# Second cross-attention: the value products of two score steps stand together at every second step

## The edit

In `batch` on TensorE, `weigh` no longer runs once in every step. In odd steps it runs for the steps s - 3 and s - 2, one right behind the other; in even steps it doesn't run.

```diff
                     score(b, u, s)
                     for i in units[first:first + 1]:
                         do(b, 1 - u, i)
-                    if s >= LAG:
-                        weigh(b, u, s - LAG)
-                    elif tail:
-                        weigh(b - 1, 1 - u, NS - LAG + s)
+                    for back in range(LAG + 1, LAG - 1, -1) if s % 2 else ():
+                        if s >= back:
+                            weigh(b, u, s - back)
+                        elif tail:
+                            weigh(b - 1, 1 - u, NS + s - back)
                     for i in units[first + 1:]:
                         do(b, 1 - u, i)
```

## The computation

```python
q = jnp.einsum('btf,hfd->bhtd', x_to, Wq) + bq[None, :, None, :]
k = jnp.einsum('bsf,hfd->bhsd', x_from, Wk) + bk[None, :, None, :]
v = jnp.einsum('bsf,hfd->bhsd', x_from, Wv) + bv[None, :, None, :]
scores = jnp.einsum('bhtd,bhsd->bhts', q, k) / jnp.sqrt(jnp.float32(DH))
attn = jax.nn.softmax(scores, axis=-1)
out = jnp.einsum('bhts,bhsd->bhtd', attn, v)
...
x = _layernorm(x + _L1_xattn_ref(x, ctx_1024, ...), axis=-1)
```

## Where the time went without the edit

| | |
|---|---|
| Time, median of 3 runs | 2690.88 us (2688.66 to 2692.64) |
| Profiled execution, its own time | 2690.65 us |
| Its span | 2688.9 us |
| TensorE matmul busy | 2544.2 us, 95% |
| TensorE weight loads busy | 1805.1 us, 67% |
| VectorE busy | 1683.0 us, 63% |
| ScalarE busy | 1346.2 us, 50% |
| GpSimd busy | 953.8 us, 35% |
| Value products of this stage (L2081) | 3072 records, mean 345 ns |
| Maxima of this stage (L2258) | 624 records, mean 646 ns |

### Profiler output for the unedited kernel

How to read it: one execution, slowest core, us unless ns; L and a number is a source line. 1 busy time by engine, 2 the same in 40 slices (tenths; PEclk the granted TensorE clock), 3 DMA queues, 4 the chain that set the end, 5 groups by cost and what they waited for, 6 DMA issues and landing times. The chain is left out here.

```text
span 2688.9 us, 43379 instructions
## 1 busy us (share of the span) xinstructions
PE 2544.2 (95%) x13772; PEld 1805.1 (67%) x13772; DVE 1683.0 (63%) x3282; ACT 1346.2 (50%) x2306; POOL 953.8 (35%) x569
## 2 busy tenths in 40 slices
PE   8889999999999999999999979769999999999898
PEld 8767777777777777777777768544454544544676
DVE  5756665666666556666566568876767767674422
ACT  0345544554455445554454456414566565656554
POOL 1035555545554555455555612121121211211111
PEclk6699999999999999999999979868999999999899
DMA  3020000000000000000000000023232322311000
GB/s 97 1 92 23 1 23 23 22 0 23 22 23 0 22 23 22 5 18 22 23 11 0 1 0 1 0 82 102 69 89 55 78 65 68 88 44 34 1 4 9
DMA packets 24810, 86.39 MB, mean 32 GB/s; under 512 B 8233, under 2 KB 10726, under 8 KB 24070
## 3 DMA queue, kind: packets, MB, share of 16 engines
q1 hardware_dynamic: 24250, 84.98, 12.2%
q10 hardware_dynamic: 432, 0.07, 0.0%
HBM read 48.61 MB, written 0.82 MB: 18 GB/s over the span
## 5 line engine op out<-in xcount | busy, mean ns | idle before, releaser
L975 POOL TENSOR_TENSOR acc<-acc,p 120x800 f32<-120x800 f32 (+1 forms) x320 | 607.4, 1898 | 535.9 <-ACT p L913 527.7
L826 PE MATMUL pvb<-p,ctxN 120*128 120x400 f32 (+1 forms) x1536 | 582.2, 501 | 4.2 <-DVE oraw L1065 3.1
L1052 DVE TENSOR_TENSOR p<-ring,krs 120x800 f32<-120x800 f32 (+1 forms) x384 | 378.4, 987 | 267.2 <-PE ring L816 240.3
L892 ACT ACTIVATE sq<-knb 120x512 f32<-120x512 f32 (+1 forms) x368 | 219.9, 597 | 549.1 <-PE knb L748 333.9
L2146 ACT ACTIVATE c_p<-c_ring 120x400 f32<-120x400 f32 (+1 forms) x768 | 344.6, 501 | 270.9 <-PE c_ring L2068 270.9
L913 ACT ACTIVATE p<-p,bias 120x800 f32<-120x800 f32 (+1 forms) x384 | 366.9, 957 | 152.9 <-DVE p L1052 151.6
L826 PEld LDWEIGHTS pvb<-p,ctxN 120*128 120x128 f32 (+1 forms) x1536 | 289.0, 189 | 149.6 <-ACT p L913 4.8
L2258 DVE TENSOR_REDUCE c_mx<-c_aux 128x1 f32<-128x480 f32 (+3 forms) x624 | 358.2, 646 | 3.8 <-PE c_aux L2050 0.9
L814 PE MATMUL ring<-qp_high,ctx_high 128*120 128x400 f32 (+1 forms) x768 | 336.7, 438 | 8.1 <-DVE p L1052 8.1
L2068 PE MATMUL c_ring<-c_qstack,c_kstack 97*120 97x400 f32 (+1 forms) x768 | 251.0, 408 | 24.2 <-ACT c_p L2146 16.8
L816 PE MATMUL ring<-qp_high,ctx_low 128*120 128x400 f32 (+1 forms) x768 | 264.8, 345 | 0.0
(11 more groups left out here) (288 smaller groups left out, 3939.1 us busy)
## 6 DMA issues: line engine op xcount, KB each, us to landing
c_kstack<-c_khigh SPq DMA_DIRECT2D x128, 180.5 KB, 3.8
ctx_in<-in_ctxT SPq DMA_DIRECT2D x16, 722.0 KB, 4.2
c_ctxT<-in_ctxT SPq DMA_DIRECT2D x16, 722.0 KB, 4.1
c_kstack<-c_klow SPq DMA_DIRECT2D x64, 180.5 KB, 3.7
ctxN<-in_ctxN SPq DMA_DIRECT2D x16, 720.0 KB
w_up<-in_w_up SPq DMA_DIRECT2D x2, 2048.0 KB
w_down<-in_w_down SPq DMA_DIRECT2D x1, 2048.0 KB
w_down<-in_w_down SPq DMA_DIRECT2D x1, 1024.0 KB
```

Of the source, the lines that this page charges most:

```text
L826: t = pe.matmul(pvb[:, a, 0:4 * L], ctxN[u][0:rows(c), c, :], p[s % 4][0:rows(c), a * 4 * L:(a + 1) * 4 * L], start=(c == 0), stop=(c == C ...
L975: pool.tensor_tensor(acc[half][0:r, :], acc[half][0:r, :], p[s % 4][0:r, :], ALU.add).then_inc(s_acc, 1)
L1052: dve.tensor_tensor(p[s % 4][0:r, :].rearrange("p (a h l) -> p a h l", a=2, h=4), ring[0:r, 2 * (i % 2):2 * (i % 2) + 2, 0:4 * L].rearrang ...
```

## A guess before measuring

TensorE was taken to set the pace only in steps 0 to 2 and 4 to 5, VectorE, the exponential and the maxima row elsewhere. 0.7 - 0.3 - 0.2 = 0.2 us in 16 batches: 2690.9 to 2688 us, range 2678 to 2698.

## Timing with the edit

Run time stayed within half a per cent, up by 0.35%.

| | before | changed |
|---|---|---|
| Time, median | 2692.56 us (2688.66 to 2697.58, 6 runs) | 2700.77 us (2699.94 to 2706.78, 6 runs) |
| Profiled execution | 2690.65 us, span 2688.9 | 2706.78 us, span 2705.0 |
| First to last score of batch 15 | 29.63 us | 42.03 us |
| Mean from batch to batch, 15 distances | 42.06 us | 42.23 us |

The changed kernel takes 1.0035 times the time of the one before (95% interval 1.0022 to 1.0049), 8.2 us more by the medians. The mean granted clock of its six executions is 0.947; that of the profiled execution before is 0.952. The profiled execution is the longest of its six, and 16.1 us longer in its span than the one before; 12.4 us of that are batch 15. (Batches are counted from 0. The last two rows are worked out from the starts of L2068 in the trace, and are the profiled executions' own.)

The account below looks back on a forecast made before the run.

Parts of the forecast that it names:

- A pair costs 0.72 us in place of 0.94, and near 0.35 us is saved every two steps: TensorE's value products: two blocks together share one entry and one exit, 0.72 us for 0.94, plus about 0.1 of entry.
- a forecast of 0.7: Steps 0 to 2 and 4 to 5, where TensorE sets the pace: two pairs save 0.7 us a batch.
- In steps 6 to 19 nothing is won, as VectorE is saturated: Steps 6 to 19: VectorE's reductions take 0.575 us each and TensorE waits for free banks, so nothing is won.
- The pair at step 7 starves VectorE by 0.3 us: Step 7: the three banks have just begun to fill; a pair between two maxima products costs an estimated 0.3 us.
- At step 19 the last maxima come 0.2 us late: Step 19: the pair delays the last maxima and the score by about 0.2 us, which goes into the row's transfer.
- In steps 20 to 23 the scores wait for the exponential and the next batch's first score for the row of maxima: Steps 20 to 23 and next step 0: TensorE's work is off the path; the score starts 2.9 us after the row's transfer.
- It ends slower if the pair costs twice a single block: Rival: a pair costs twice 0.47 us, no drain is saved, up to 14 us lost, 2705 us; chance of slower 0.24.
- A net of 0.2 us less in each of 16 batches: Whole kernel: 0.7 - 0.3 - 0.2 = 0.2 us less in each of 16 batches, 3 us in all.

## Looking back

### Why the prediction was wrong

The prediction was 2688 us (2678 to 2698), a small gain; the kernel became 0.35% slower, 2700.8 us. Two steps of the sum failed: it counted the last batch like the 15 that prepare a next one (here called preparing batches), and it put the cost of pairs in steps 20 to 23 at nothing. **The main cause is TensorE's granted clock in the last batch.** With two value blocks standing together at odd steps, even steps have no work while the scores wait for the exponential. In the profiled execution the clock fell from 2.4 to 1.2 GHz there and the last batch took 42.0 us in place of 29.6. That fall in the middle of the batch is seen in this one trace; how far it is at work in the other executions rests on times and mean clocks. With the last batch's products single again the kernel was 1.0008 times the one before in place of 1.0035, about 7 us less, of which the pairs' own work is only 1.0 us. With the pairs kept and their idle time filled by useless products the batch took 31.1 us at full clock, the kernel was 0.9995 times the one before, and the mean granted clock of its executions was 0.951 in place of 0.947.

Point by point:

- *A pair costs 0.72 us in place of 0.94, and near 0.35 us is saved every two steps.* The mechanism was right and the size too large: a pair occupies TensorE for 0.82 us. In steps 0 to 5 the saving was 0.57 us a batch, for a forecast of 0.7: 0.29 us in steps 0 and 1 and 0.26 in 4 and 5, in place of 0.35 each, and next to nothing in 2 and 3, as forecast. The Trainium skill, "TensorEngine Tiling (Array Packing)", section "Tiling Modes", says that changing the tiling mode drains TensorE. The trace agrees as far as it goes: 0.21 us of idle weight loads before and 0.32 behind the block of 32-column products, paid once for a pair.
- *In steps 6 to 19 nothing is won, as VectorE is saturated.* Right, nearly: steps 6 to 18 took 0.10 us less, step 19 apart.
- *The pair at step 7 starves VectorE by 0.3 us.* It didn't happen: 23 reductions follow one another from 2053.85 without a gap. The order was misread: a step with three preparing units has one of them ahead of its scores, so VectorE has its work before the pair begins.
- *At step 19 the last maxima come 0.2 us late.* Right in kind: the last reduction waits 0.34 us for its product, and the step is 0.34 us longer.
- *In steps 20 to 23 the scores wait for the exponential and the next batch's first score for the row of maxima, so that the sum has no term for pairs there.* **This step failed.** The wait for the row rested on one boundary between batches, where the next score came 2.9 us after the transfer's issue. Of the kernel before, 12 of the other 14 come at 2.48 to 2.51 us, and the next batch's score follows step 23's after the same 1.22 us as the scores before it: the row was there, and the steps themselves set the time. A step there is a loop of scores and exponential of 1.22 us, which leaves room for one block (0.47 us) and not for two (0.82 us); steps 21 and 23 grew by 0.26 and 0.24 us, 7.5 us over 15 batches. With those steps single the batch fell from 42.23 to 41.73 us and the kernel to 0.9960 times the one before.
- *It ends slower if the pair costs twice a single block.* The rival named the right side for the wrong reason; pairs do save work.
- *A net of 0.2 us less in each of 16 batches.* **This step failed by most.** The last batch prepares no next one, so it has nothing to put into the even steps, and the sum had no term for the clock: it took an idle stretch beside the path as free. Between the profiled executions the account is +0.17 us in 15 batches, 2.6; +1.0 in the last batch by its own work; +11.4 there by the clock (42.03 less the 30.62 that the batch took at full clock in the kernel with pairs in the last batch alone); +2.8 behind the last score, where the low clock goes on at first. Unrounded that makes 17.75, less 1.62 that the changed execution was ahead at the stage's first score: 16.13 us, the whole difference of the spans. By the medians, 8.2 us, the kernel pays about half of it. The Trainium skill, "TensorE: Matmul & The Clock Gate", section "A second HAM failure mode: psum-queue depth-cycling", tells of a kernel whose TensorE stands idle for moments between groups of matmuls and whose clock swings between its two levels for that; the trace here agrees, with idle stretches of 0.65 us in every second step before the clock goes from 1.00 to 0.50; but in the one traced execution with pairs in the last batch alone such stretches went by at 1.00 up to the batch's last score.

### What to carry to other kernels

Grouping matmuls of one tile shape saves their drains only where TensorE is never out of work; where it waits in a loop with another engine, small blocks that fill each wait were worth more here than few large ones (0.5 us a batch). Ask of each stage, the last batch without its side work above all, whether the regrouping opens an idle stretch: after one in every second step the clock fell here to half for 44 us, and two steps took 4.12 us in place of 2.66. And before a wait is taken as the limit of a loop, read it at several turns of the loop: here 12 of 15 agreed, and the one that was read was not among them.

### What the runs showed of the hardware that was not expected

- TensorE was busy for 11.18 of 13 us in the single form (2478 to 2491 of the kernel before; clock 1.00) and for 9.98 of 13 us in the paired form (clock 1.00 then, falling 3 us later). Idle stretches of 0.65 us between dense work went before a fall to half clock, in one profiled execution for 44 us from the middle of the batch on, in another only behind its last score. The executions of one kernel differ: with pairs in the last batch alone ten of them took 2690.8 to 2706.5 us at mean granted clocks of 0.952 to 0.944.
- At half clock the score-exponential loop goes from 1.28 to 1.68 us a step, a step with a pair from 1.38 to 2.44 us. The exponential's 0.45 us stay the same, so the loss is less than the factor of two where ScalarE takes part in the loop.
- Useless matmuls in the idle time made the changed kernel faster: with 24 products more it took 0.9995 times the time of the kernel before, in place of 1.0035.
